# Top 16 taken on logits, with the final stage's norms and input sums moved into the last layer

## The edit

In the final stage the largest 8 are searched on the logits, their first entry gives the maximum, and the exponentials go to a buffer of their own (`weight`, in `w_raw`). The low part `ht_lo` comes ahead of the replacement, and the product compares logits and multiplies weights. The -1 of the ELU moves into the last layer's `beta2`. In all layers the product with gamma1 waits for `x_split` in place of the maximum. In the last layer GpSimd adds the kernel's input behind the sum with `b2`, and VectorE takes the moments of that sum there too; the final stage's GpSimd step begins with a wait for `kept_done`.

```diff
 def gather_bias(l, u, follows=True):
     wait_alone(pool, norm1_done, u + 1)
     if follows:
-        wait_alone(pool, max_done, u + 2)
+        wait_alone(pool, x_split, u + 2)
...
     nc.gpsimd.tensor_tensor(hb, h[:, :, :], row(l, "gamma1"), ALU.mult).then_inc(gamma1_done, 1)
     wait_alone(pool, gamma1_done, u + 1)
+    if follows:
+        wait_alone(pool, max_done, u + 2)
     nc.gpsimd.tensor_tensor(hb, hb, row(l, "b2"), ALU.add).then_inc(h_bias_done, 1)
...
+nc.gpsimd.tensor_scalar(last_shift, last_shift, -1.0, None, ALU.add).then_inc(row_bias_set, 1)
...
-with pool.Fori(0, GROUPS - 2) as g:
-    step(last, t0 + g, last, last)
+def last_step(d, follows=True):
+    t, first = t0 + d, isinstance(d, int) and d == 0
+    if follows:
+        attend(t + 2)
+    gather_scale(last, t + 1)
+    gather_bias(last, t + 1, follows)
+    if not first:
+        add_input(d - 1)
+    feed_scale(last, t, None if first else GROUPS + d - 1)
...
 def final_step(k, p):                       # GpSimd
-    if not (isinstance(k, int) and k + 3 >= GROUPS):
-        add_input(k + 3, 1 - p, (k + 3) // 2)
-    if not (isinstance(k, int) and k + 2 >= GROUPS):
-        relu_root(GROUPS + k + 2)
-        final_mask(k + 2, p, (k + 2) // 2)
+    wait_alone(pool, kept_done, k + 1)
     if not (isinstance(k, int) and k == 0):
         add_result(k - 1)
+    if not (isinstance(k, int) and k + 2 >= GROUPS):
+        final_mask(k + 2, p, (k + 2) // 2)
...
-    exps(UNITS + k, scale=1.0)              # ScalarE
+    exps(UNITS + k, weight, 1.0)
...
-    nc.scalar.activation(elu_neg, elu_neg, ACT.Exp, scale=-1.0).then_inc(elu_exp, 1)
-    act.wait_ge(elu_exp, d + 1)
-    nc.scalar.activation(elu_neg, elu_neg, ACT.Copy, bias=-1.0).then_inc(elu_done, 1)
+    nc.scalar.activation(elu_neg, elu_neg, ACT.Exp, scale=-1.0).then_inc(elu_done, 1)
...
 def complete(...):                          # VectorE, the layers
-    if final is not None:
-        final_moments(final)
...
     norm2_moments(t)
     if enters:
         enter(t + AHEAD)
+    if final is not None:
+        final_moments(final)
...
-with dve.Fori(0, GROUPS - 2) as g:
-    complete(t0 + g, l_after=last)
+with dve.Fori(1, GROUPS - 2) as g:
+    complete(t0 + g, l_after=last, final=g - 1)
...
 def top_eight(d):
-    wait_alone(dve, exp_done, UNITS + d + 1)
+    wait_alone(dve, leaky_done, d + 1)
     for c in range(TILES):
         ins = nc.vector.max(top8[:, c, :], prob[:, c, :])
     ins.then_inc(top8_done, 1)
     wait_alone(dve, top8_done, d + 1)
+    nc.vector.tensor_scalar(neg_max[:, :], top8[:, :, 0], -1.0, None, ALU.mult).then_inc(max_done, 1)
...
 def keep(d):
     dve.wait_ge(next8_done, d + 1)
+    dve.wait_ge(exp_done, UNITS + d + 1)
     kth = TOP - 8 - 1
     for c in range(TILES):
-        ins = nc.vector.scalar_tensor_tensor(prob[:, c, :], prob[:, c, :],
-                                             next8[:, c, kth:kth + 1], prob[:, c, :],
+        ins = nc.vector.scalar_tensor_tensor(weight[:, c, :], prob[:, c, :],
+                                             next8[:, c, kth:kth + 1], weight[:, c, :],
                                              ALU.is_ge, ALU.mult)
     ins.then_inc(kept_done, 1)
...
 def final_step(k, p):                       # VectorE
-    row_max(u)
+    final_logits(k)
+    top_eight(k)
     if more:
         h_low(u + 1)
-    if not (isinstance(k, int) and k + 2 >= GROUPS):
-        final_moments(k + 2)
-    top_eight(k)
+    replace_top(k)
     keep_top(k)
+    keep(k)
+    if isinstance(k, int) and k == 0:
+        final_moments(GROUPS - 1)
```

More of the change, by code:

```diff
@@ L112, in gnn_adjacency_kernel @@
         relu_var_eps = sb("relu_var_eps", [P, TILES], F32)
-        relu_rstd = sb("relu_rstd", [P, TILES], F32)
+        relu_rstd = sb("relu_rstd", [P, GROUPS, TILES], F32)
         neg_mean = sb("neg_mean", [P, TILES], F32)
-        relu_shift = sb("relu_shift", [P, TILES], F32)
+        relu_shift = sb("relu_shift", [P, GROUPS, TILES], F32)
         top_lists = sb("top_lists", [P, 2, TILES, 8], F32)
@@ L138, in gnn_adjacency_kernel @@
         wo_hi, wo_lo = x_hi[:, 0:KB, :], x_lo[:, 0:KB, :]
-        wo_raw = w_raw[:, 1, 0:KB * D].rearrange("p (k d) -> p k d", k=KB)
+        wo_raw = vec[:, 0, 2:2 + KB, :]
+        weight = w_raw[:, 0, :].rearrange("p (c n) -> p c n", n=N)
         wa, wa_hi, wa_lo = src_dst[:, 0, :], dst_hi, dst_lo
@@ L204, in gnn_adjacency_kernel @@
         gamma2_done = sem("gamma2_done")
-        xin_loaded = [sem(f"xin_loaded{i}") for i in range(2)]
+        xin_loaded = sem("xin_loaded")
         adj2_loaded = [sem(f"adj2_loaded{i}") for i in range(2)]
@@ L221, in gnn_adjacency_kernel @@
         neg_part = sem("neg_part")
-        elu_exp = sem("elu_exp")
         elu_done = sem("elu_done")
@@ L375, in _, with load_x @@
             load_weights(LAYERS - 1, 3)
+            def load_x(d):
+                if not (isinstance(d, int) and d == 0):
+                    wait_alone(sp, xin_loaded, DMA * d)
+                if not (isinstance(d, int) and d < 2):
+                    wait_alone(sp, x1_done, d - 1)
+                sp.dma_start(w_raw[:, bass.ds(d % 2, 1), :].rearrange("p s (c d) -> p (s c) d",
+                                                                      c=TILES),
+                             dram_group(x_rows, d)).then_inc(xin_loaded, DMA)
             sp.wait_ge(w_split, CHUNKS * LAYERS)
-            sp.dma_start(w_raw[:, 0, :].rearrange("p (c d) -> p c d", c=TILES),
-                         dram_group(x_rows, 0)).then_inc(xin_loaded[0], DMA)
+            load_x(0)
+            load_x(1)
+            sp.wait_ge(x_ready, GROUPS)
             sp.dma_start(wo_raw, w_out.rearrange("(k p) d -> p k d", p=P)).then_inc(wo_loaded, DMA)
-            sp.wait_ge(x_ready, GROUPS)
             sp.dma_start(vec[:, 0, 0:2, :].rearrange("p v d -> p (v d)"),
@@ L385, in _ @@
                 load_mask((LAYERS - 1) * GROUPS + g + 3)
-            def load_x(d, slot):
-                sp.dma_start(w_raw[:, slot, :].rearrange("p (c d) -> p c d", c=TILES),
-                             dram_group(x_rows, d)).then_inc(xin_loaded[slot], DMA)
+                load_x(g + 2)
+            load_x(GROUPS - 1)
             def load_adj(d, slot):
@@ L402, in final_io @@
             def final_io(j, p):
-                if not (isinstance(j, int) and j + 4 >= GROUPS):
-                    wait_alone(sp, x1_done, j + 3)
-                    load_x(j + 4, p)
                 if not (isinstance(j, int) and j + 3 >= GROUPS):
@@ L411, in final_io @@
                     store_out(j - 1, 1 - p)
-            sp.wait_ge(wa_split, 1)
-            load_x(1, 1)
             for slot in range(2):
@@ L417, in _ @@
                 load_adj(slot, slot)
-            for d in (2, 3):
-                sp.wait_ge(x1_done, d - 1)
-                load_x(d, d % 2)
             sp.wait_ge(mask3_done, 1)
@@ L450, in relu_root @@
                 wait_alone(pool, relu_eps_done, n + 1)
-                if not (isinstance(n, int) and n == 0):
-                    wait_alone(pool, relu_done, n)
-                nc.gpsimd.tensor_tensor(relu_rstd[:, :], relu_var_eps[:, :], minus_half[:, :],
+                root_row, shift_row = (part[:, bass.ds(n % GROUPS, 1), :].rearrange(
+                    "p g c -> p (g c)") for part in (relu_rstd, relu_shift))
+                nc.gpsimd.tensor_tensor(root_row, relu_var_eps[:, :], minus_half[:, :],
                                         ALU.pow).then_inc(relu_rstd_done, 1)
                 wait_alone(pool, relu_rstd_done, n + 1)
-                nc.gpsimd.tensor_tensor(relu_shift[:, :], neg_mean[:, :], relu_rstd[:, :],
+                nc.gpsimd.tensor_tensor(shift_row, neg_mean[:, :], root_row,
                                         ALU.mult).then_inc(relu_shift_done, 1)
@@ L528, in _ @@
             fold_row_bias(1, LAYERS)
-            pool.wait_ge(row_bias_set, 2)
+            last_shift = vec[:, LAYERS - 1, VEC.index("beta2"), :]
+            nc.gpsimd.tensor_scalar(last_shift, last_shift, -1.0, None, ALU.add
+                                    ).then_inc(row_bias_set, 1)
+            pool.wait_ge(row_bias_set, 3)
             with pool.Fori(0, GROUPS - AHEAD) as t:
@@ L540, in _, with add_input @@
             last, t0 = LAYERS - 1, (LAYERS - 1) * GROUPS
-            with pool.Fori(0, GROUPS - 2) as g:
-                step(last, t0 + g, last, last)
-            def add_input(d, slot, k):
-                wait_alone(pool, xin_loaded[slot], DMA * (k + 1))
+            def add_input(d):
+                wait_alone(pool, xin_loaded, DMA * (d + 1))
+                wait_alone(pool, x_ready, t0 + d + 1)
                 nc.gpsimd.tensor_tensor(unit_state(d), unit_state(d),
-                                        w_raw[:, slot, :].rearrange("p (c d) -> p c d", c=TILES),
+                                        w_raw[:, bass.ds(d % 2, 1), :].rearrange(
+                                            "p s (c d) -> p (s c) d", c=TILES),
```

(77 more changed lines are left out.)

## What the kernel has to compute

```python
h = relu(layernorm(x))
x1 = x + layers(h)        # three times:
    # attn = softmax(mask(leaky(si + sj + b)));  h = layernorm(x + attn @ x) * g1 + beta1
    # x = layernorm(h + gelu(h @ W1 + b1) @ W2 + b2) * g2 + beta2
h = relu(layernorm(x1))
Wh = h @ W
e = leaky(Wh @ a1 + (Wh @ a2).T);  e = where(adj > 0, e, -9e15)
attention = softmax(e)
kth = top_k(attention, 16)[-1]
attention = where(attention < kth, 0, attention)
out = x1 + elu(attention @ Wh)
```

## The kernel as it stood

| | before |
|---|---|
| median of 3 runs | 1741.37 us |
| the profiled execution's own time | 1743.03 us |
| its span in the trace | 1741.0 us |
| TensorE busy | 1603.8 us (92%) |
| VectorE busy | 1436.3 us (83%) |
| ScalarE busy | 1246.5 us (72%) |
| GpSimd busy | 889.5 us (51%) |
| mean granted TensorE clock | 0.962 |

### Profiler output for the unedited kernel

One profiled execution on the slowest core, in us unless ns is written; L12 is line 12 of the kernel. 1 busy time (PEld: TensorE's weight loads), 2 busy tenths in 40 slices (PEclk: granted clock), 3 DMA queues, 4 the chain that ended last, 5 costly groups with the idle time before them and its releaser, 6 DMA issues.

```text
span 1741.0 us, 35414 instructions
## 1 busy us (share of the span) xinstructions
PE 1603.8 (92%) x10752; PEld 1482.1 (85%) x10752; DVE 1436.3 (83%) x4027; ACT 1246.5 (72%) x2457; POOL 889.5 (51%) x727
## 2 busy tenths in 40 slices
PE   3799999999999999999999999999999987787872
PEld 3689899998999999999999899999999877677772
DVE  6698989899878788787887888787888579999994
ACT  3787887878767777777777777777777556666663
POOL 2265555556445545455453545455454655665642
PEclk9899999999999999999999999999999998988996
DMA  5201010111010000000001100000000032223101
GB/s 186 99 30 60 30 60 30 60 36 37 13 31 13 6 12 6 12 6 12 12 6 55 37 12 6 12 6 12 12 6 1 25 98 73 72 84 97 60 25 36
DMA packets 54505, 64.75 MB, mean 37 GB/s; under 512 B 2625, under 2 KB 47169, under 8 KB 54337
## 3 DMA queue, kind: packets, MB, share of 16 engines
q1 hardware_dynamic: 54464, 64.25, 11.5%
HBM read 51.66 MB, written 12.58 MB: 37 GB/s over the span
## 4 chain that ended last, share of the span: by engine, by line
PE 73%; DVE 19%; issue 3%; ACT 2%; POOL 1%; DVEq 1%; DMA 0%; POOLq 0%; SPq 0%; ACTq 0%
PE y_ps L796 11%; PE y_ps L798 11%; PE y_ps L797 11%; PE z_ps L796 9%; PE z_ps L797 9%; PE z_ps L798 8%; DVE prob L1365 5%; PE s_ps L796 3%; PE s_ps L798 3%; PE s_ps L797 3%; PE z_ps L840 3%; DVE relu_stats L1039 2%; DVE pt_lo L1148 2%; PE s_ps L819 2%; DVE g_raw L1353 2%
## 5 line engine op out<-in xcount | busy, mean ns | idle before, releaser
L796 PE MATMUL y_ps<-w_hi,gt_hi 128*128 128x256 f32 x1536 | 440.4, 287 | 0.0
L797 PE MATMUL y_ps<-w_lo,gt_hi 128*128 128x256 f32 x1536 | 436.2, 284 | 0.0
L798 PE MATMUL y_ps<-w_hi,gt_lo 128*128 128x256 f32 x1536 | 436.0, 284 | 0.0
L652 ACT ACTIVATE z_ps<-z_ps,b_col 128x512 f32<-128x512 f32 x384 | 254.2, 662 | 163.3 <-PE z_ps L798 148.0
L487 POOL TENSOR_TENSOR h_bias<-h,vec 128x1024 f32 (+1 forms) x48 | 115.5, 2406 | 395.0 <-DVE neg_max L1132 392.7
L796 PE MATMUL z_ps<-ht_hi,w_hi 128*128 128x512 f32 x768 | 304.9, 397 | 11.6 <-DVE ht_lo L1177 10.6
L1183 DVE TENSOR_TENSOR gt_lo<-z_ps,gt_hi 128x512 fp32r<-128x512 f32 x384 | 261.0, 683 | 48.7 <-ACT gt_hi L655 47.6
L797 PE MATMUL z_ps<-ht_lo,w_hi 128*128 128x512 f32 x768 | 300.7, 391 | 0.0
L798 PE MATMUL z_ps<-ht_hi,w_lo 128*128 128x512 f32 x768 | 299.6, 390 | 0.0
L797 PEld LDWEIGHTS y_ps<-w_lo,gt_hi 128*128 128x128 f32 x1536 | 296.4, 193 | 1.9
L796 PEld LDWEIGHTS y_ps<-w_hi,gt_hi 128*128 128x128 f32 x1536 | 296.3, 193 | 1.9
(11 more groups left out here) (121 smaller groups left out, 3863.9 us busy)
## 6 DMA issues: line engine op xcount, KB each, us to landing
h_bias<-in_adj SPq DMA_DIRECT2D x19, 512.0 KB, 5.2
state<-in_x SPq DMA_DIRECT2D x16, 512.0 KB, 3.6
mask<-mask_store SPq DMA_DIRECT2D x32, 256.0 KB, 2.6
w_raw<-in_x SPq DMA_DIRECT2D x16, 512.0 KB, 4.6
out_x<-state SPq DMA_DIRECT2D x16, 512.0 KB, 3.3
w_raw<-in_adj SPq DMA_DIRECT2D x13, 512.0 KB, 4.4
w_raw<-in_w SPq DMA_DIRECT2D x12, 512.0 KB, 4.3
mask_store<-mask SPq DMA_DIRECT2D x16, 256.0 KB, 4.2
```

What stands on the lines that cost most here:

```text
L652: nc.scalar.activation(z_ps[:, f % RING, :], z_ps[:, f % RING, :], ACT.Gelu, bias=b1_col[:, bass.ds(l * FB + f, 1)]).then_inc(g_done, 1)
L796: nc.tensor.matmul(out_ap, l_hi, r_hi, start=(first and n == 0), stop=False)
L797: nc.tensor.matmul(out_ap, l_hi, r_lo, start=False, stop=False)
L798: ins = nc.tensor.matmul(out_ap, l_lo, r_hi, start=False, stop=(last and n == len(pairs) - 1))
```

## A guess before measuring

VectorE was taken to bound the final stage, with TensorE taking over after the change. From 1741 us, less 53 in the final stage's steps and 5 in its last, plus 4 in the third layer: 1687 us, 8 times in 10 between 1662 and 1714.

## On the chip

New time over old: 0.9745, so faster.

The kernel after takes 1697.18 us, the median of 4 runs (1695.32 to 1697.59), against 1741.91 us before; the ratio is 0.9745, with a 95% interval of 0.9727 to 0.9763. The profiled execution has a span of 1695.5 us and a mean granted TensorE clock of 0.982.

What follows compares the result with a forecast made beforehand.

Steps and rivals of the forecast that it cites:

- the final stage: Final stage: 3.3 us a step gained over 16 steps, 53 us, and about 5 us more in the last step.
- The main cause: Final stage: VectorE sets the pace; its product contends with GpSimd's sums for SBUF; four products fall from 5.87 to about 1.6 us.
- The new bound: Final stage: TensorE takes over, some 14.3 us of matmuls a step, 16.3 us with its waits.
- the cost in the layers: Third layer: TensorE is full, moments and 2.5 us sums mostly fit in slack; 4 us charged.
- the earlier gamma1 product: Layers: GpSimd's product with gamma1 released earlier gains nothing where TensorE is full.
- slack: Third layer: VectorE busy 33.87 and GpSimd 20.60 of 40 us, so added moments and sums mostly fit.
- The strongest way to a slower kernel: Product slow by itself, final stage gains only 40 us; third layer's TensorE delayed 65 us: 1766 us; slower given 0.04.

## Review

### Why the prediction was right, and which term was mis-sized

The forecast was 1687 us, between 1662 and 1714; the kernel took 1697.18 us. Two errors partly cancel in it: the final stage gave 63 us where I had 58, and the layers cost 17.6 us where I had 4.

**The main cause was right.** VectorE set the pace of the final stage, and its largest item, the product of the weights with the comparison, was slow because GpSimd's sums ran beside it. I read that from two rows, 1.46 us a tile beside GpSimd and 0.41 us for the same kind of operation with GpSimd idle. With one wait added to the kernel before, so that GpSimd's sum of the result begins behind the product, the product fell to 0.48 us a tile and the kernel from 1738.87 to 1700.15 us: 39 us, out of the 45 that the whole change gives. Within the final stage that wait gives 44 of the 63 us; the 19 us that the rest of the change adds there are nearly lost again in the layers, which the one wait leaves as they were. TensorE's granted clock rose at the same time, from 0.89 to 1.00, but of the 40.5 us that fourteen steps lost with the one wait, 35.5 us are busy time of VectorE. The clock's part was not measured by itself.

The Trainium skill ("SBUF — State Buffer", section "Who interferes with whom") states the contention as a lock: VectorE and GpSimd share a pair of ports, and an operation of VectorE with two inputs in SBUF blocks while a GpSimd instruction that reads SBUF holds it; so does one in a mode that takes both of VectorE's pairs of ports, which an operation with one input can enter. For two inputs the trace agrees: in the kernel before, four products that began ahead of two sums of GpSimd took 5.87 us and ended 0.28 us behind the second sum (the sums from 1577.07 to 1579.63 and from 1579.79 to 1582.13 us, the products from 1576.54 to 1582.41 us). The second sum:

```profile
1579.79 2.34 POOL L565 TENSOR_TENSOR state<-state,vec 128x1024 f32 x1 [0.16 <-POOL state L562]
```

In the kernel with the one wait added, a negation of four numbers, which has one input, began beside a sum, took 2.01 us instead of 0.17 and ended with the sum; the trace does not show in which mode it ran.

**The new bound was right.** I said that TensorE takes over, with 14.3 us of matmuls a step and waits that make it 16.3 us. Measured: 13.8 us of matmuls (193.78 us in 14 steps) in a step of 15.91 us. That it is a loop and not TensorE's work alone was shown by putting the low part of the transposed features behind the replacement of the largest 8 again: the low part came 1.53 us later, eleven of fourteen steps grew by 1.51 to 1.58 us (three with a lower granted clock by some 3.1 us), and the kernel took 1722.19 us. The final stage gave 55 us in its steps and 8 us in the last one, where I had 53 and 5.

**The term that failed is the cost in the layers.** I charged 4 us, all to the third layer; it was 17.6 us: 12.2 us in the first layer and some 7 us in the third, less 1.7 us by which the first step ended earlier. The larger part is in a layer that I did not look at. I wrote that the earlier gamma1 product (GpSimd's product with gamma1, released by an earlier signal) gains nothing where TensorE is full, and stopped there; it can also lose. In the first layer VectorE makes the masks just behind the signal that now releases the product. The mask's instruction went from 0.69 to 2.60 us, beside GpSimd's product of 2.52 us, and ended 0.56 us behind it: the contention that I had seen in the final stage. Each of twelve steps went from 27.96 to 28.98 us: 12.2 us. With the product waiting for the maximum again in the first two layers alone, the step was 27.96 us and the kernel took 1685.86 us, 11 us less by the medians and 9 us by the ratios to the kernel before, 0.9696 and 0.9745.

In the third layer I counted idle time and called it slack. VectorE was busy 33.87 us of 40 there, but the added 1.8 us of moments stand right ahead of the split of the transposed weights, for which TensorE waits next. TensorE waited for that split once in each of 13 steps, 9.4 us in all, and before the change once in all, 0.9 us. With three quarters of the moments left out this wait was back to 0.9 us, the step went from 28.05 back to 27.51 us and the kernel to 1689.26 us. This costs about 7 us in 13 steps, not 4.

In the third layer, on the other hand, the early product gains, which I had put at nothing: with it behind the maximum in all layers the input's sum came late, the moments waited 2.3 us a step for it, the steps grew to 30.3 us and more, and the kernel took 1720.75 us.

**The strongest way to a slower kernel** was that the product is slow by itself and that moments and sum, over 4 us, delay TensorE in nearly every step of the third layer. The first is refuted by the product's 0.48 us; of the second, priced at some 4 us a step, 0.55 us came true.

### What to carry to other kernels

Where an instruction takes a multiple of its usual time, look for what the other engine runs beside it before taking work away: moving one wait gave here most of what the whole change gave. When a wait is moved earlier, go through every place that the helper serves, each layer's prologue included, and ask what runs beside the released work there. Idle time of an engine is slack only up to the next thing that another engine waits for, so the place to try first for added work is behind that thing; no run here tried it.

### What the runs showed of the hardware

Not every GpSimd instruction held VectorE. Beside one of GpSimd's sums of two tensors a 128x4 negation took 2.01 us. In the kernel after the same negation ran at 1570.61 us, inside GpSimd's making of a mask (1569.13 to 1571.90 us, one input), and took 0.17 us. In the kernel before with the one wait added, the first product of the comparison ran beside the end of such a mask (1553.85 to 1556.63 us, the products from 1556.07 us), and the four still took 1.67 us. The Trainium skill ("SBUF — State Buffer", section "Who interferes with whom") says that an operation of VectorE with two SBUF inputs contends with a GpSimd instruction that reads SBUF. These masks read SBUF, so for those products the measurement differs from it, and decides; the spans of GpSimd in a trace are rough, and no run took the masks apart further.

The number of GpSimd's inputs does not tell the two cases apart. A copy of one tensor by GpSimd did hold a product of two inputs in VectorE, and a product of the same form just behind it shows the usual time (kernel after, third layer):

```profile
1208.18 1.03 POOL L468 CAST x_hi<-state 128x1024 fp32r x1
```

```profile
1208.63 0.86 DVE L1100 SCALAR_TENSOR_TENSOR g_raw<-state,vec 128x256 bf16<-128x256 f32 x1
...
1210.03 0.41 DVE L1100 SCALAR_TENSOR_TENSOR g_raw<-state,vec 128x256 bf16<-128x256 f32 x1
```

The product ends 0.28 us behind the copy, and it does so, within 0.01 us, at each of the 45 copies from 99 us on. What sets the masks apart stays open.

TensorE's granted clock went from 0.89 on average in 14 steps of the final stage before to 1.00 after, with 218.85 and 193.78 us for the same matmuls. TensorE was busy 79% of the time before. With the one wait added to the kernel before the clock was 1.00 as well, with 194.88 us. What raised it was not tested by itself.
